# Layer 1's matrix of sums over tokens, taken as rounded products of split input

## What was changed

x is loaded into a tile of 256 columns. ScalarE rounds it, half a batch at a time, into `xr` (between two columns of ones and two of twos). VectorE makes half of the rounded part, `xhalf`, and the low part, `xlow` = x - xr, in rings of three halves. TensorE accumulates M = xhalf' xr + xlow' xr, and the matrix is G = M + M', with M' by TensorE transposes; this leaves out xlow' xlow. The columns beside it give the sums. The one-column products for the mean (`G[:, k, C]`) move ahead of the wait for prod.

```diff
@@ def fold_layer1(nc, io, keep):
+XH = 3
+
+
 def fold_layer1(nc, io, keep):
 
 
     Wqk, Mv, x, cb, bn_scale, bn_shift = (keep[k] for k in ("Wqk", "Mv", "x", "cb", "bn_scale", "bn_shift"))
     ident = keep["ident"]
     with Scope(nc, "fold") as s:
-        x_all = s.sb("x_all", [P, B * NT, C + 1])
+        x_all = s.sb("x_all", [P, B * NT, C])
+        xr = s.sb("xr", [P, B * NT, C + 4], F32R)
+        xhalf = s.sb("xhalf", [P, XH * NT // 2, C], F32R)
+        xlow = s.sb("xlow", [P, XH * NT // 2, C], F32R)
+        M = s.sb("M", [P, CT, C + 4])
         WaT = s.sb("WaT", [P, CT, QKV])
         WmT = s.sb("WmT", [P, CT, QKV])
         AaT = s.sb("AaT", [LORA, C])
@@ -124,15 +131,17 @@
         consts = s.sem("consts")
         lora_a, lora_p, wm_done, wmp_done = (s.sem(n) for n in ("lora_a", "lora_p", "wm_done", "wmp_done"))
         comb_ps, comb_done, wvt_ps, wv_done = (s.sem(n) for n in ("comb_ps", "comb_done", "wvt_ps", "wv_done"))
-        gram_ps, gram_done, h_ps, prod_done = (s.sem(n) for n in ("gram_ps", "gram_done", "h_ps", "prod_done"))
+        gram_done, h_ps, prod_done = (s.sem(n) for n in ("gram_done", "h_ps", "prod_done"))
         stat_ps, stat, pow_done, fold_ps = (s.sem(n) for n in ("stat_ps", "stat", "pow_done", "fold_ps"))
+        xr_done, xhalf_done, xlow_done, gram_free = (s.sem(n) for n in ("xr_done", "xhalf_done", "xlow_done", "gram_free"))
+        m_done, mt_ps = s.sem("m_done"), s.sem("mt_ps")
         Wqk_hi, x_hi, x_lo, Mv_hi = (s.sem(n) for n in ("Wqk_hi", "x_hi", "x_lo", "Mv_hi"))
 
         with nc.Block(no_gpsimd_drain=True) as block:
             @block.sync
             def _(sp):
                 for b in range(B):
-                    sp.dma_start(x_all[:, b * NT:(b + 1) * NT, 0:C],
+                    sp.dma_start(x_all[:, b * NT:(b + 1) * NT, :],
                                  io["x"][b * T:(b + 1) * T, :].rearrange("(n p) c -> p n c", p=P)).then_inc(x_in[b], 16)
                     if b == 0:
                         sp.dma_start(AaT[:, :], io["AaT"]).then_inc(w_in, 16)
@@ -153,6 +162,15 @@
                 act.dma_start(gamma[:, :], io["gamma"]).then_inc(c_in, 16)
                 act.dma_start(beta[:, :], io["beta"]).then_inc(c_in, 16)
                 act.dma_start(ident[:, :], io["ident"]).then_inc(c_in, 16)
+                def rounded(b):
+
+                    act.wait_ge(x_in[b], 16)
+                    for h in range(2):
+                        n0 = b * NT + h * NT // 2
+                        nc.scalar.activation(xr[:, n0:n0 + NT // 2, 2:C + 2], x_all[:, n0:n0 + NT // 2, :], ACT.Copy).then_inc(xr_done, 1)
+
+                for b in range(B):
+                    rounded(b)
                 act.wait_ge(c_in, 112)
                 act.wait_ge(wm_done, 2)
                 nc.scalar.activation(Wqk[0][:, :, :], WmT[:, :, 0:2 * C], ACT.Copy).then_inc(Wqk_hi, 1)
@@ -168,7 +186,8 @@
 
             @block.gpsimd
             def _(pool):
-                nc.gpsimd.memset(x_all[:, :, C:C + 1], 1.0).then_inc(consts, 1)
+                nc.gpsimd.memset(xr[:, :, 0:2].bitcast(F32), 1.0)
+                nc.gpsimd.memset(xr[:, :, C + 2:C + 4].bitcast(F32), 2.0).then_inc(consts, 1)
                 nc.gpsimd.memset(ones[:, :], 1.0).then_inc(consts, 1)
                 nc.gpsimd.memset(nhalf[:, :], -0.5).then_inc(consts, 1)
                 pool.wait_ge(consts, 3)
@@ -186,11 +205,21 @@
             def _(pe):
                 def gram(b):
 
-                    pe.wait_ge(x_in[b], 16)
-                    for n in range(b * NT, (b + 1) * NT):
-                        for k in range(CT):
-                            last = nc.tensor.matmul(psG[k][:, 0:C + 1], x_all[:, n, k * P:(k + 1) * P],
-                                                    x_all[:, n, :], start=(n == 0), stop=(n == B * NT - 1))
+                    for h in range(2):
+                        pe.wait_ge(xhalf_done, 2 * b + h + 1)
+                        for i in range(NT // 2):
+                            n, r = b * NT + h * NT // 2 + i, (2 * b + h) % XH * (NT // 2) + i
+                            for k in range(CT):
+                                nc.tensor.matmul(psG[k][:, 2:C + 4], xhalf[:, r, k * P:(k + 1) * P],
+                                                 xr[:, n, 2:C + 4], start=(n == 0), stop=False)
+                        pe.wait_ge(xlow_done, 2 * b + h + 1)
+                        for i in range(NT // 2):
+                            n, r = b * NT + h * NT // 2 + i, (2 * b + h) % XH * (NT // 2) + i
+                            for k in range(CT):
+                                for lo, hi in ((0, 2), (2, C + 2)) if n == 0 else ((0, C + 2),):
+                                    last = nc.tensor.matmul(psG[k][:, lo:hi], xlow[:, r, k * P:(k + 1) * P], xr[:, n, lo:hi],
+                                                            start=False, stop=(n == B * NT - 1))
+                        last.then_inc(gram_free, 1)
                     return last
 
                 pe.wait_ge(consts, 1)
@@ -224,8 +253,15 @@
                         last = nc.tensor.transpose(psX[:, d * C + k * P:d * C + (k + 1) * P],
                                                    WmT[:, k, 2 * C + d * P:2 * C + (d + 1) * P], ident[:, :])
                 last.then_inc(wvt_ps, 1)
-                gram(3).then_inc(gram_ps, 1)
-
+                gram(3)
+
+                pe.wait_ge(wv_done, 1)
+                for k in range(CT):
+                    pe.wait_ge(m_done, k + 1)
+                    for q in range(CT):
+                        last = nc.tensor.transpose(psX[:, q * C + k * P:q * C + (k + 1) * P],
+                                                   M[:, k, 2 + q * P:2 + (q + 1) * P], ident[:, :])
+                last.then_inc(mt_ps, 1)
                 pe.wait_ge(gram_done, 1)
                 for c in range(CT):
                     for lo, hi in ((0, 512), (512, QKV)):
@@ -234,16 +270,16 @@
                                                     WmT[:, k, lo:hi], start=(k == 0), stop=(k == CT - 1))
                     last.then_inc(h_ps, 1)
 
+                for d in range(DT):
+                    for k in range(CT):
+                        nc.tensor.matmul(psG[0][:, DT + d:DT + d + 1], WmT[:, k, d * P:(d + 1) * P],
+                                                G[:, k, C:C + 1], start=(k == 0), stop=(k == CT - 1))
                 pe.wait_ge(prod_done, 2)
                 pe.wait_ge(consts, 2)
                 for d in range(DT):
                     for k in range(CT):
-                        nc.tensor.matmul(psG[0][:, d:d + 1], prod[:, k, d * P:(d + 1) * P], ones[:, 0:1],
+                        last = nc.tensor.matmul(psG[0][:, d:d + 1], prod[:, k, d * P:(d + 1) * P], ones[:, 0:1],
                                          start=(k == 0), stop=(k == CT - 1))
-                for d in range(DT):
-                    for k in range(CT):
-                        last = nc.tensor.matmul(psG[0][:, DT + d:DT + d + 1], WmT[:, k, d * P:(d + 1) * P],
-                                                G[:, k, C:C + 1], start=(k == 0), stop=(k == CT - 1))
                 last.then_inc(stat_ps, 1)
 
                 pe.wait_ge(stat, 8)
@@ -258,6 +294,20 @@
 
             @block.vector
             def _(dve):
+                def split(b):
+
+                    for h in range(2):
+                        n0, r0 = b * NT + h * NT // 2, (2 * b + h) % XH * (NT // 2)
+                        dve.wait_ge(xr_done, 2 * b + h + 1)
+                        if 2 * b + h >= XH:
+                            dve.wait_ge(gram_free, 2 * b + h + 1 - XH)
+                        nc.vector.tensor_scalar(xhalf[:, r0:r0 + NT // 2, :], xr[:, n0:n0 + NT // 2, 2:C + 2].bitcast(F32),
+                                                0.5, None, ALU.mult).then_inc(xhalf_done, 1)
+                        nc.vector.tensor_tensor(xlow[:, r0:r0 + NT // 2, :], x_all[:, n0:n0 + NT // 2, :],
+                                                xr[:, n0:n0 + NT // 2, 2:C + 2].bitcast(F32), ALU.subtract).then_inc(xlow_done, 1)
+
+                split(0)
+                split(1)
                 dve.wait_ge(w_in, 48)
                 for k in range(CT):
                     dve.wait_ge(lora_a, k + 1)
@@ -269,15 +319,22 @@
                 dve.wait_ge(lora_p, 1)
                 nc.vector.tensor_tensor(WmpT[:, :, :], WpT[:, :, :],
                                         psM[:, :].rearrange("p (k e) -> p k e", k=CT), ALU.add).then_inc(wmp_done, 1)
+                split(2)
                 dve.wait_ge(comb_ps, 1)
                 nc.vector.tensor_copy(Wcomb[:, :, :], psM[:, :].rearrange("p (k e) -> p k e", k=CT)).then_inc(comb_done, 1)
+                split(3)
                 dve.wait_ge(wvt_ps, 1)
                 nc.vector.tensor_copy(Wv[:, :, :], psX[:, :].rearrange("p (k e) -> p k e", k=CT)).then_inc(wv_done, 1)
                 dve.wait_ge(Wqk_hi, 1)
```

(11 more changed lines are left out.)

## What the kernel has to compute

```python
xa = jnp.einsum('btc,dc->btd', x, Wm_attn)        # Wm_attn: 768 x 256
mean = xa.mean(axis=(0, 1))
var = xa.var(axis=(0, 1))
xa = (xa - mean) * jax.lax.rsqrt(var + EPS) * bn_gamma + bn_beta
q, k, v = jnp.split(xa, 3, axis=-1)
...                                               # causal attention, projections
x = _layernorm(x + _L0_attn_ref(...))
x = _layernorm(x + _L0_xattn_ref(...))            # cross attention
x = _layernorm(x + _L0_ffn_ref(...))              # attention, then 8 experts, 2 chosen
```

## Where the time went without the edit

| what | value |
| --- | --- |
| median of 3 runs | 2228.86 us (2220.86 to 2234.93) |
| profiled execution | 2227.77 us, its span 2226.0 us |
| busy over the span | PE 89%, DVE 64%, ACT 53%, POOL 16% |
| first product of G starts, last copy of G ends | 7.26 us, 44.86 us |
| loads of x, 4 of 1024 KB, issue to landing | 13.2 us median; the second is issued at 3.13 us |
| ScalarE's table load, ahead of its first activation | 1.28 us |
| DVE copy of G out of PSUM, 257 columns | 0.43 us |
| DVE tensor_scalar in SBUF, 128 and 256 columns | 0.28 us, 0.35 us |
| second prod (L283) starts, ends | 50.38 us, 51.33 us |
| one-column products, L241, then L245, 24 records each | 3.06 us, 5.26 us |
| first product of layer 1's attention | 71.89 us |

### Profiler output for the unedited kernel

The page is one execution under the profiler, slowest core; times in us unless marked ns, Lnnn a source line. Parts: engine busy times, 40 slices in busy tenths (PEclk is TensorE's granted clock), DMA queues, the critical chain, the costliest instruction groups (busy, mean ns, idle before and its releaser), DMA issues. The chain is left out here.

```text
span 2226.0 us, 36336 instructions
## 1 busy us (share of the span) xinstructions
PE 1986.8 (89%) x13216; PEld 1479.7 (66%) x13216; DVE 1419.5 (64%) x3102; ACT 1173.9 (53%) x2121; POOL 351.0 (16%) x449
## 2 busy tenths in 40 slices
PE   8899978999999999999967888988888988639996
PEld 6788847888888888888854344444444544326775
DVE  1567646767777676767755466666676667327776
ACT  0344437868777686867722355545555546422221
POOL 0222100000000000000022012032030020204554
PEclk9899989999999999999987599889999989769998
DMA  4302120000000000000023213121321212040110
GB/s 147 94 13 67 37 80 10 11 1 20 11 10 20 1 20 1 11 1 10 30 52 65 55 29 58 30 67 30 54 34 33 46 30 49 10 129 29 57 42 26
DMA packets 69838, 84.54 MB, mean 38 GB/s; under 512 B 15432, under 2 KB 60448, under 8 KB 69408
## 3 DMA queue, kind: packets, MB, share of 16 engines
q1 hardware_dynamic: 68336, 81.29, 14.8%
q10 hardware_dynamic: 1328, 0.92, 0.2%
HBM read 39.97 MB, written 16.78 MB: 25 GB/s over the span
## 5 line engine op out<-in xcount | busy, mean ns | idle before, releaser
L1847 DVE TENSOR_REDUCE soft_mx<-soft_bank 128x1 f32<-128x512 f32 (+3 forms) x640 | 377.2, 631 | 135.0 <-PE soft_bank L1564 84.4
L1725 ACT ACTIVATE soft_pT<-soft_psS 128x1024 f32<-128x1024 f32 (+3 forms) x384 | 292.8, 811 | 187.1 <-PE soft_psS L1595 137.7
L1082 DVE TENSOR_TENSOR attn_pT<-attn_ring,attn_pT 128x512 fp32r<-128x512 f32 (+1 forms) x320 | 218.3, 683 | 134.2 <-ACT attn_pT L1003 134.1
L1003 ACT ACTIVATE attn_pT<-attn_ring 128x512 fp32r<-128x512 f32 (+1 forms) x320 | 193.9, 606 | 136.5 <-PE attn_ring L951 69.3
L1060 DVE TENSOR_REDUCE attn_nmax<-attn_psS 128x1 f32<-128x616 f32 x256 | 203.3, 795 | 56.2 <-PE attn_psS L83 54.4
L1554 PE MATMUL soft_bank<-keep_ks,soft_qs 48*128 48x512 f32 (+3 forms) x768 | 166.3, 453 | 63.2 <-DVE soft_mx L1847 60.4
L993 ACT ACTIVATE soon_prob<-soon_prob,attn_rinv 128x616 f32<-128x616 f32 x256 | 203.7, 831 | 0.0
L984 ACT ACTIVATE soon_prob<-attn_psS,attn_nmax 128x616 f32<-128x616 f32 x256 | 200.0, 785 | 5.5 <-DVE attn_nmax L1060 5.1
L1554 PEld LDWEIGHTS soft_bank<-keep_ks,soft_qs 48*128 48x128 f32 x768 | 77.7, 203 | 175.3 <-DVE soft_mx L1847 134.7
L951 PE MATMUL attn_ring<-share_ident,soon_prob 128*128 128x128 f32 (+1 forms) x1280 | 191.2, 272 | 1.0 <-DVE attn_pT L1082 0.6
L1609 PE MATMUL soft_psO<-soft_pT,soon_prob 128*32 128x512 f32 (+3 forms) x1536 | 186.5, 561 | 0.0
(11 more groups left out here) (317 smaller groups left out, 4243.9 us busy)
## 6 DMA issues: line engine op xcount, KB each, us to landing
soft_qs<-soft_qk SPq DMA_DIRECT2D x180, 64.0 KB, 2.4
keep_ks<-soft_qk SPq DMA_DIRECT2D x180, 64.0 KB, 2.4
x_layer<-attn_xn SPq DMA_DIRECT2D x12, 512.0 KB, 2.9
fold_x_all<-in_x SPq DMA_DIRECT2D x4, 1024.0 KB, 13.2
keep_xT<-in_xT SPq DMA_DIRECT2D x4, 1024.0 KB, 6.6
keep_x<-x_attended SPq DMA_DIRECT2D x4, 1024.0 KB, 5.6
keep_xn<-x_layer SPq DMA_DIRECT2D x4, 1024.0 KB, 7.2
out<-moe_acc SPq DMA_DIRECT2D x16, 256.0 KB, 2.1
```

The source lines that it names most:

```text
L1003: nc.scalar.activation(pT[0][0:rows, g % PT_RING, :], ring[at["p", u, j] % RING][0:rows, :], ACT.Copy).then_inc(p_hi, 1)
L1082: nc.vector.tensor_tensor(pT[1][0:rows, g % PT_RING, :], ring[at["p", u, j] % RING][0:rows, :], pT[0][0:rows, g % PT_RING, :].bitcast(F32) ...
L1725: nc.scalar.activation(pT[:, (2 * u + z) % 4, :, 0:wd], psS[z][:, :, 0:wd], ACT.Exp, scale=SCALE3).then_inc(exp_done, 1)
L1847: nc.vector.tensor_reduce(heads, bank[at[name] % RING3][:, 0:len(zs) * wd].rearrange("p (z w) -> p z w", w=wd), X, ALU.max).then_inc(dve_r ...
```

## On the chip

Change in run time: -0.48%.

The changed kernel takes 2217.33 us (median of 20 runs, 2197.39 to 2227.66) against 2228.66 us (20 runs, 2217.82 to 2238.27). The ratio is 0.9952, with a 95% interval of 0.9929 to 0.9975: between 5.6 and 15.8 us less. The profiled execution has a span of 2215.7 us. Single runs of either kernel spread over 20 to 30 us, so the stage is read in the traces, and the whole only in the medians. The runs of the changed kernel are the longer the lower their mean granted clock is: 2197.39 us at 0.939, 2227.66 us at 0.921.

What follows compares the result with a forecast made beforehand. TensorE bounded the opening stage; after the change VectorE's work would. 7.4 us for the earlier matrix plus 1 us for the filled wait less 1.5 us for clock gave 7 us of 2229: 2222 us, between 2211 and 2233 us.

Steps and rivals of the forecast that it cites:

- TensorE sheds 14 us: Opening stage, matrix of sums: 64 float32 products of 0.45 us become 128 rounded ones of about 0.115 us, 14 us off TensorE.
- VectorE then sets the end, near 35.5 us, and the matrix is ready at 37.5 us: Opening stage: VectorE gets 16 us more work and ends last; matrix ready near 37.5 instead of 44.9 us, 7.4 us gained.
- Copying, transposing and adding takes 2 us: Opening stage, after VectorE's end near 35.5 us: copying, transposing and adding the halves takes 2 us until the matrix is ready.
- The mean products fill a wait of 1 us: One-column mean products, moved ahead of the wait for prod: they fill a wait of 1 us, gaining another 1 us.
- 1.5 us for a lower clock behind the matrix: Stage behind the matrix: 1.5 us taken off the gain for a lower clock, since TensorE now idles often.
- The way to the slower side: Clock stays at half through the gappy rounded products and the 5.43 us of float32 products behind the matrix: 2238 us.
- Nothing behind the stage changes: Rest of the kernel, behind the opening stage: no change in time claimed.

## Afterwards

### Why the prediction came out right in the whole, and where it missed

The forecast was 2222 us, 7 us less, between 2211 and 2233 us. Measured were 2217.33 against 2228.66 us, 11.3 us less (5.6 to 15.8). That range was set by the spread of single runs and would have held no change at all too, so the total says little about the mechanism. In the opening stage, where 7 us were forecast, 12.6 us were gained: three terms of the sum came out better than put down (2.6 us at the matrix, 1.8 us for the order, 1.5 us for the clock). The main cause is the cheaper product: a rounded product of 258 columns takes 0.119 us where a float32 product of 257 columns took 0.45 us, so the stretch from the first to the last product of the matrix fell from 36.80 to 23.96 us, on an engine that was busy all through it. With the one-column products put back in their old order the rest of the change alone still measured 2219.97 against 2226.52 us; with only the new order, the kernel before measured 2221.12 against 2225.86 us. Read at one granted clock (0.928, lines through the runs of each kernel), the whole change gives 11.1 us and the change without the new order 9.2 us, both estimates.

- **TensorE sheds 14 us: right, a little large.** It shed 12.84 us. The spacing came out 0.004 us above the 0.115 us that was assumed, and the first group of eight took 2.06 us instead of 1.12 us, as long as such a group took at a granted clock of 0.50 in another run (2.09 us). The first product starts 1.41 us later, behind one rounding and one halving. The table load of ScalarE, 1.28 us, ran while the load of x was still under way and cost nothing.
- **VectorE then sets the end, near 35.5 us, and the matrix is ready at 37.5 us: wrong, the step that failed.** VectorE's chain ended at 31.89 us, TensorE's at 32.63 us, and the matrix was ready at 34.91 us. I took a pair of halving and subtraction as 0.75 + 1.21 us, and they start 1.74 us apart, 1.3 us over six pairs; the second megabyte, put at 16.3 us by the median of four loads, had been rounded from 15.11 us on, so that its first halving started at 16.21 us instead of 17.4 us; and the gaps of about 1 us between VectorE's operations did not come: from 16.21 to 31.89 us it never waited. With the halving left out, 4.9 us less of VectorE, the matrix came only 0.65 us earlier. With the low products taken twice, no other engine loaded, it came 8.2 us later. TensorE sets it. But VectorE stands right behind: with most high products left out (6.7 us of TensorE) the matrix came no earlier (37.96 us; near 35 us by estimate without a late load and the operations that GpSimd slowed), and with both left out 5.27 us earlier. VectorE's chain was put 3.6 us too late, and so the gain to the matrix was put at 7.4 us and is 9.95 us.
- **Copying, transposing and adding takes 2 us: right.** It took 2.28 us, against 0.80 us for the two copies before. About 0.25 us of it is an addition of two columns that took 0.84 us beside GpSimd's subtractions; in the run with the low products twice, where GpSimd had finished, it took 0.17 us and the whole step 2.03 us.
- **The mean products fill a wait of 1 us: too small.** In the pair of traces the stretch behind H fell from 9.27 to 6.48 us; over all traces old and new order differ by 2.6 us. The wait of 1.05 us is filled, and more of the 48 one-column records (two to a float32 product) run before the clock falls: 24 take 2.73 us at full clock (granted 1.00) and 5.26 us at half (0.50). In the old order all of the last 24 ran at half; in the changed kernel the last 24 took 4.01 us (mean 0.66). How much this gives changes from run to run: with the new order alone in the old kernel it gave 1.42 us, and the clock had fallen by the start of the last 24.
- **1.5 us for a lower clock behind the matrix: did not occur.** H, the product of the matrix with the weights, took 5.43 us in both kernels. The granted clock stayed at 1.00, and TensorE had hardly a gap from 12.5 us on (8.20 of 8.20 us, then 11.93 of 12.00 us busy); the wait for the finished matrix just ahead of H (0.72 of 2.30 us busy) did not bring it down. The loss is real where longer gaps are: with most high products left out, TensorE was busy for 1.22 of 4.00 us and waited 2.72 us for VectorE, the granted clock fell to 0.50, and H took 8.08 us. The Trainium skill, TensorE: Matmul & The Clock Gate, section "What's actually happening", says that the throttled clock is the default and activity releases it; these rows agree (H in 5.43 us behind a busy stretch, in 8.08 us behind an idle one).
- **The way to the slower side** (half clock all through the rounded products) did not happen, for the same reason.
- **Nothing behind the stage changes: right within what can be seen.** From the first product of the attention to the end the traces take 2154.1 us before and 2156.4 us after. In six other executions whose code there is the same it takes between 2143.3 and 2157.9 us: it varies by more than the whole gain. It goes with the mean granted clock of the execution (2143.3 us at 0.934, 2157.9 us at 0.924); what makes that clock differ is open. The 12.6 us of the stage and the 11.3 us of the medians agree within the interval.

### What to carry to other kernels

Where a float32 product holds the stage, a split into rounded products can pay even with twice the products: here 128 at 0.119 us replaced 64 at 0.45 us. The engine that makes the parts must keep up, and which of the two chains ends last is told by both sums, made with the times from start to start (1.74 us for a pair here) and not with durations; here they ended within 1 us of one another, and relieving either alone brought next to nothing. Products of one column, which let the clock fall, are best started at once behind wide ones: here filling a wait of 1 us was worth 2.6 us on average. Where single runs scatter more than the gain but lie on a line over their mean granted clock, compare the kernels at one clock.

### What the runs showed of the hardware that was not expected

- VectorE and GpSimd slow each other, as the traces show them side by side; no run took the GpSimd work away. VectorE's halving of 1024 columns takes 0.69 us alone and 1.79 us beside GpSimd's subtractions, its own subtraction 1.22 us and 2.20 us, an addition of two columns 0.17 us and 0.84 us, and GpSimd's four operations 5.01 us alone and up to 8.24 us together. A copy out of PSUM took 0.68 us beside GpSimd as well. In the changed kernel the subtraction at 30.17 us took 1.72 us instead of 1.21 us, and TensorE's later end hid that; the addition of two columns made the matrix about 0.25 us later. The Trainium skill, SBUF — State Buffer, section "SBUF: two separate sides", says that the two share a port pair as an exclusive lock: a VectorE operation in a two-port mode or with two inputs in SBUF, or a GpSimd operation, holds it for the whole instruction if it starts first, and the other blocks. The durations agree with that, the 0.84 us for two columns above all.
- The column of the granted clock shows 1.00 from the start, also where the first eight products take 2.06 us instead of 1.12 us. At the start of a kernel the durations have to be read beside it.
- The moment at which the clock falls behind H is not fixed: all 24 of the second one-column records ran at half clock in one trace with the new order (5.26 us, granted 0.50), and only some of them in the others (3.73 to 5.14 us).
